# A residual add that reads PSUM, and an edge product padded to 128 rows, in a graph network layer

**Trace summary.** One profiled execution on the slowest core, in us unless ns is written; L12 is line 12 of the kernel. 1 busy time (PEld: TensorE's weight loads), 2 busy tenths in 40 slices (PEclk: granted clock), 3 DMA queues, 4 the chain that ended last, 5 costly groups with the idle time before them and its releaser, 6 DMA issues.

```text
span 760.7 us, 16979 instructions
## 1 busy us (share of the span) xinstructions
PE 695.3 (91%) x2566; PEld 368.4 (48%) x2567; DVE 627.0 (82%) x2206; ACT 617.1 (81%) x1434; POOL 533.4 (70%) x740
## 2 busy tenths in 40 slices
PE   0399999999999999999998999998999999999987
PEld 0154454555555554545444444455465555555453
DVE  2787888888888887888777878874899999999886
ACT  0598888888888888888787888787888898888885
POOL 7777777777777777777777777743577675666563
PEclk9999999999999999999999999999999999999999
DMA  5798888898898988888887888864999999999998
GB/s 137 198 303 276 279 287 278 291 292 288 267 299 273 290 279 281 283 281 277 272 275 246 280 276 275 266 201 171 295 322 270 318 326 348 340 352 341 358 360 300
DMA packets 118762, 215.89 MB, mean 284 GB/s; under 512 B 18858, under 2 KB 20268, under 8 KB 118732
## 3 DMA queue, kind: packets, MB, share of 16 engines
q1 hardware_dynamic: 106188, 189.87, 74.2%
q0 software_dynamic: 12544, 25.72, 13.0%
HBM read 135.56 MB, written 79.96 MB: 283 GB/s over the span
## 4 chain that ended last, share of the span: by engine, by line
PE 44%; ACT 15%; DMA 15%; issue 13%; DVE 5%; ACTq 2%; POOL 2%; POOLq 1%; SPq 1%; DVEq 1%
DMA xg<-x_in,hu_i 12%; ACT zn L642 7%; PE bank L795 5%; PE bank L1022 5%; PE bank L770 5%; PE bank L774 5%; PE bank L1055 4%; PE bank L764 4%; PE bank L757 4%; PE bank L1023 4%; PE bank L776 4%; PE bank L787 3%; ACT m2t L671 2%; ACT dist L983 2%; ACT high L974 1%
## 5 line engine op out<-in xcount | busy, mean ns | idle before, releaser
L421 POOL DMA_INDIRECT xg<-x_in,hu_i x392 | 382.9, 977 | 119.8 <-DMA xg<-x_in,hu_i 104.6
L890 POOL TENSOR_TENSOR low<-msgs,high 128x128 fp32r<-128x128 f32 x259 | 132.2, 523 | 76.6 <-ACT high L974 73.2
L642 ACT ACTIVATE zn<-xn,shift,rstd 128x128 f32<-128x128 f32 x392 | 160.2, 482 | 1.9 <-DVE shift L549 1.9
L1022 PE MATMUL bank<-hot,low 128*128 128x512 f32 x259 | 135.7, 524 | 10.8 <-issue 4.4
L920 DVE TENSOR_SCALAR hot<-node,dst_f,minus_base 128x512 fp32r<-128x512 f32 x185 | 103.0, 596 | 11.1 <-issue 7.6
L764 PE MATMUL bank<-ht,w_uh 128*128 128x512 f32 x196 | 105.4, 620 | 5.0 <-ACT hu_last L663 3.2
L507 DVE BATCH_NORM_STATS2 bn<-xg 128x6 f32<-128x128 f32 x392 | 80.6, 278 | 33.8 <-DMA xg<-x_in,hu_i 33.7
L566 DVE TENSOR_SCALAR xg<-xg,rstd,shift 128x128 f32<-128x128 f32 x392 | 104.9, 362 | 1.8
L1023 PE MATMUL bank<-hot,high 128*128 128x512 f32 x259 | 103.2, 398 | 0.0
L1055 PE MATMUL bank<-u_t,w_out 128*128 128x512 f32 x196 | 100.5, 595 | 1.0 <-ACT u_t L1007 1.0
L498 DVE BATCH_NORM_STATS2 bn<-xn 128x6 f32<-128x128 f32 x392 | 94.2, 276 | 0.0
(11 more groups left out here) (89 smaller groups left out, 1078.5 us busy)
## 6 DMA issues: line engine op xcount, KB each, us to landing
xh_o<-x_t_in SPq DMA_DIRECT2D x98, 256.0 KB, 3.5
xh_scratch<-xh_o SPq DMA_DIRECT2D x98, 256.0 KB
hu_i<-hu_scratch SPq DMA_DIRECT2D x98, 256.0 KB, 4.4
xh_i<-xh_scratch SPq DMA_DIRECT2D x98, 256.0 KB, 4.5
out<-xh_o SPq DMA_DIRECT2D x98, 256.0 KB, 4.5
xn<-x_in SPq DMA_DIRECT2D x48, 512.0 KB, 5.4
hu_scratch<-xh_i SPq DMA_DIRECT2D x85, 256.0 KB
xg<-x_in,hu_i POOLq DMA_INDIRECT x392, 3.3
```

The costliest lines, as they stand in the source:

```text
L421: pool.indirect_dma_start(xg[:, slot, t, :], None, x, bass.IndirectOffsetOnAxis(ap=ends_all[:, s, t:t + 1], axis=0), engine_sem=s_made).th ...
L642: ins = act.activation(zn[:, slot % 2, t - 8, :], xn[:, slot, t - 8, :], ACT.Relu, bias=shift[:, slot % 2, t:t + 1], scale=rstd[:, slot % ...
L890: return pool.tensor_tensor(low[:, at, :], msgs[:, k, :], high[:, at, :].bitcast(F32), ALU.subtract)
L1022: pe.matmul(to, low[:, at, :], hot[:, at, :], start=start, stop=False, skip_group_check=True)
```

**Old kernel.**

| what | value |
|---|---|
| median of 3 runs | 764.22 us (764.07 to 764.25) |
| profiled execution | 762.43 us, span 760.7 us |
| TensorE busy | 695.3 us, 91% |
| VectorE busy | 627.0 us, 82% |
| ScalarE busy | 617.1 us, 81% |
| GpSimd busy | 533.4 us, 70% |
| DMA, mean over the span | 284 GB/s |

**Reference program.**

```python
# x: 50000 x 128, src and dst: 25000 edges (sorted by dst), edge_attr_32: 25000 x 32
h = jnp.maximum(_layernorm(x, axis=-1), 0.0)
msg_input = jnp.concatenate([h[src], h[dst], edge_attr], axis=-1)
m = jax.nn.relu(msg_input @ Wm1 + bm1)
messages = jax.nn.relu(m @ Wm2 + bm2)
agg = jax.ops.segment_sum(messages, dst, num_segments=N)
u = jax.nn.relu(jnp.concatenate([h, agg], axis=-1) @ Wu1 + bu1)
return x + h + (u @ Wu2 + bu2)
```

**Modification.**

`x_plus_h` reads the transposed h from the PSUM bank `p_tr[2 + n]` and no longer from `ht`. For that ScalarE's wait for the earlier add goes, and TensorE's node transposes of a step wait for the adds of the step before, half by half. `w_edge` and `edge` get 128 partitions; VectorE zeroes rows 32 to 127 of both once at the start, and TensorE waits for that once. The DMAs fill the first 32 rows as before.

```diff
-        w_edge = sb("w_edge", [DE, D])
+        w_edge = sb("w_edge", [P, D])
...
+        s_pad = sem("edge_rows_padded")
...
-            edge = sb("edge", [DE, 4, W], on=one)
+            edge = sb("edge", [P, 4, W], on=one)
...
-                eng.dma_start(edge[:, slot], edge_t[:, bass.ds(s * W, W)]).then_inc(s_ed[slot], 16)
+                eng.dma_start(edge[0:DE, slot], edge_t[:, bass.ds(s * W, W)]).then_inc(s_ed[slot], 16)
...
             def start_table(dve, did):
 
+                for rows in (slice(DE, 2 * DE), slice(2 * DE, P)):
+                    dve.memset(w_edge[rows], 0.0).then_inc(s_pad, 1)
+                    dve.memset(edge[rows], 0.0).then_inc(s_pad, 1)
                 dve.wait_ge(s_ext, 32)
...
-                    dve.scalar_tensor_tensor(out=xh_o[:, half, n, :], in0=ht[:, half, 2 + n, :], scalar=b_out[:],
+                    dve.scalar_tensor_tensor(out=xh_o[:, half, n, :], in0=p_tr[2 + n][:], scalar=b_out[:],
                                              in1=xh_o[:, half, n, :], op0=ALU.add, op1=ALU.add).then_inc(s_xh, 1)
...
                 def relu_nodes(s, slot, use):
-                    if at_least(s, 2):
-                        act.wait_ge(s_xh, 2 * (s - 1))
...
                 pe.wait_ge(s_cst, 9)
+                pe.wait_ge(s_pad, 4)
...
                         if at_least(s, 1):
                             pe.wait_ge(s_htn, 2 * (s - 1) + q + 1)
+                            pe.wait_ge(s_xh, 2 * (s - 1) + q + 1)
```

More of the change, by code:

```diff
@@ L312, in sync_1 @@
                     sp.dma_start(ext_all[:, a, :], ext_d[a].partition_broadcast(P)).then_inc(s_ext, 16)
-                for to, of in ((w_src, wm1[0:D]), (w_dst, wm1[D:2 * D]), (w_edge, wm1[2 * D:2 * D + DE]), (w_msg, wm2),
+                for to, of in ((w_src, wm1[0:D]), (w_dst, wm1[D:2 * D]), (w_edge[0:DE], wm1[2 * D:2 * D + DE]), (w_msg, wm2),
                                (w_ua, wu1[D:2 * D])):
```

**Outcome.** The kernel needs nearly the same time, 0.44% less.

The change made the kernel faster: 759.89 us median (758.81 to 761.36, four runs) against 764.14 us of the kernel before in the same comparison, a ratio of 0.9956, 95% interval 0.9941 to 0.9972. Forecast were 766.4 us and slower.

What follows compares the result with a forecast made beforehand. The prediction took GpSimd's gathers to bound the first stage from about 300 us on. The last step's 3.0 us, less about 0.35 (edge product and follower) and 0.5 (earlier root), left net about 2.2 us slower: 766.4 us, range 763.5 to 767.8.

Steps and rivals of the forecast that it cites:

- The edge product and the one behind it fall to 0.86 us each: First stage, TensorE: edge product from 1.05 us and source product from 1.06 to 0.86, 0.39 us less in each of 49 steps.
- These 0.39 us a step do not reach the end, because the gathers set the pace: First stage: TensorE's 19 us in all are lost waiting, as GpSimd's gathers set the pace from about 300 us on.
- The gathers go on at 1.29 us each, idle time included: First stage, GpSimd: one gather issued every 1.29 us, 10.3 us a step, never waiting for TensorE in any amount.
- The add from PSUM saves a little of its 0.75 us, off the path: First stage, VectorE's add: reading PSUM saves at most a little of its 0.75 us, off the path.
- In steady steps the new wait costs nothing: Steady steps, node transposes: the new wait is already implied, as ScalarE's scaled tiles come after VectorE's adds.
- The last step stalls for 3.0 us, 2.2 net: First stage's end: TensorE waits for the add until 514.34 us, finishing at 514.8 against 511.8; net about 2.2 us later.
- the 0.5 us that the sum took off for an earlier root: First stage's end: VectorE's root comes about 0.5 us earlier when ScalarE is less behind, taken off the 3.0 us.

**Why the prediction was wrong.**

The forecast was 766.4 us (763.5 to 767.8), slower; measured were 759.89 us, a ratio of 0.9956 (0.9941 to 0.9972). The main cause is that VectorE's add, while it read two operands from the SBUF, held up GpSimd's gathers, which set the pace of the first stage. Reading one operand from PSUM ends that: gathers that start while an add runs took 1.130 us in the mean before (41 of them) and 0.941 after (45), and all 392 gathers 375.0 us in place of 382.9. Those 41 account for 7.6 of these 7.9 us (0.185 us each over an undisturbed 0.945). GpSimd idles some 0.31 us before each gather in both traces, so the last one is issued 7.9 us earlier. With the PSUM read alone, and the last step kept from stalling, the kernel took 757.07 us, a ratio of 0.9936 (0.9913 to 0.9960).

Point by point:

- *The edge product and the one behind it fall to 0.86 us each.* Right. All three products start 0.86 us apart.
- *These 0.39 us a step do not reach the end, because the gathers set the pace.* Right in its ground; only, the gathers set the pace from the start and not from about 300 us on, as GpSimd never pauses more than 0.48 us between two of them. The 128 rows alone even made the kernel slower, 767.41 us (1.0063): more gathers were held by an add, and longer, and all took 388.6 us. With the last step kept from stalling, the PSUM read alone gave a ratio of 0.9936 and the PSUM read with the 128 rows 0.9893. So there the 128 rows do bring 0.43%, some 3.3 us, and most of it again through the gathers, which are 2.6 us shorter.
- *The gathers go on at 1.29 us each, idle time included.* This is the step that failed. The rate was taken from the profile of before as a constant of GpSimd, so the sum had nothing for it. It was a mean of undisturbed gathers of 0.94 us and of held ones of up to 1.5 us, each with some 0.31 us of idle time before it, and the change acts on the held ones. In the stretch from 300 to 400 us the mean gather went from 981 to 955 ns; over the stage this is the 7.9 us.
- *The add from PSUM saves a little of its 0.75 us, off the path.* Right of its length (750 to 746 ns) and wrong of its effect. Its cost stood on GpSimd's line: a gather begun 0.08 to 0.61 us into the add ended some 0.82 us after it.
- *In steady steps the new wait costs nothing.* Right. TensorE's idle time before the node transposes went from 29.7 to 33.3 us in all, and 3.22 us of that is the last step's stall.
- *The last step stalls for 3.0 us, 2.2 net.* The mechanism was right (the stall was 3.22 us, 3.15 with the PSUM read alone) and the net size off. From the issue of the last gather to the second stage's first product it took 19.0 us before and 22.1 with the PSUM read alone, where the clock stayed at full; this is 3.1 us more, so the 0.5 us that the sum took off for an earlier root do not show. In the profiled run of the whole change it took 24.5 us: the granted clock was 0.77 and 0.89 in two stretches of 10 us from 500 us on, in which TensorE stood still for 3.22 us and then worked on. The term left out is the half clock: the product behind the stall, 1.10 us before, took 1.92. With the whole change and without that wait the kernel took 754.14 us, so the stall with its clock costs about 0.6 to 0.7% of the time (ratios of 0.9956 and, in a second comparison, 0.9967 against 0.9893).

So the sum is 7.9 us gained with the gathers and 5.5 us lost at the end of the stage in the profiled pair; the median gained 4.25 us. The profiled run of the change was the slowest of four, and that of before was faster than the four it was compared with, which accounts for part of the difference. Of the second stage's 2.34 us head start 1.2 us were also lost until the end of that trace: from its first product on that stage took 236.8 us before, 238.0 in this profile and 236.4 in a second profile of the same change, so this is scatter of that stage.

The Trainium skill states a rule of this kind. "GPSIMD Engine Reference", section Specifications, says that GpSimd's SBUF interfaces are shared with VectorE and that VectorE's instructions with two SBUF inputs contend for them. "SBUF — State Buffer", section SBUF: two separate sides, calls the shared pair an exclusive lock that whoever starts first keeps for the whole instruction; an instruction with two SBUF inputs counts there only against a GpSimd operation that reads the SBUF. The gather reads its row numbers from there (`hu_i` in its line). The trace of before agrees for most gathers that come second: one begun 0.13 us into an add ran 1.44 us, 0.50 us longer than an undisturbed one. It differs in two points: the 9 gathers that began within the first 0.05 us of an add took 0.94 us, and no add was held by a gather begun before it. One that began 0.37 us into a gather took its usual 0.75 us, and all 76 that began during a gather took 0.74 to 0.75.

**What to carry to other kernels.**

When an engine's stream sets the pace, look at the spread of its instructions and not at their mean: lay the long ones beside what other engines do at that moment, as the cause may be an instruction that is off every chain. On this chip an elementwise operation of VectorE with both inputs in the SBUF, beside a stream of GpSimd gathers, may be worth feeding from PSUM even if it gets no shorter itself. And where a new wait is free in the steady steps, look for the one step at the end with another order, and give that one the old path.

**Not expected of the hardware.**

- A shorter step of one engine made the kernel slower: with 128 rows in the edge product and nothing else changed, the gathers took 388.6 us in place of 382.9, and the time was 767.41 us, 0.6% more, since more gathers met an add (47 for 41) and took longer there (1.215 us for 1.130). A gather that began within 0.05 us of the add's start was not held at all, one from 0.08 us on until the add was over, so a small shift of the meetings changes their cost.
- A 32-row product takes 0.19 us more than one of 128 rows with the same 512 columns between 128-row products, and the product behind it 0.20 us more.
- A stall of TensorE of 3.22 and of 3.31 us was followed by the lower of its two clocks (1.2 for 2.4 GHz) for several products in the two profiles of the whole change, and by none of it in the profile of the PSUM read alone, with a stall of 3.15 us. The ten runs of the kernel with the PSUM read alone spread from 758.51 to 764.91 us: 758.5 to 759.6 in the three where the mean granted clock was 0.999 to 1.000, 763.2 to 764.9 in the five where it was 0.992 to 0.994. That the clock behind the stall makes this spread is not shown: it cost some 2.4 us in the profiles, and in the runs of the kernel before beside them the time does not follow the clock (760.74 us at 0.994, 763.73 at 0.999).
